# Changing how a graph-and-FFN kernel drains its last two row tiles

**Profile.** How to read it: one execution, slowest core, us unless ns; L and a number is a source line. 1 busy time by engine, 2 the same in 40 slices (tenths; PEclk the granted TensorE clock), 3 DMA queues, 4 the chain that set the end, 5 groups by cost and what they waited for, 6 DMA issues and landing times.

```text
span 1270.9 us, 21444 instructions
## 1 busy us (share of the span) xinstructions
PE 1227.0 (97%) x6372; PEld 1034.0 (81%) x6372; DVE 1103.4 (87%) x2943; ACT 681.0 (54%) x888; POOL 770.7 (61%) x590
## 2 busy tenths in 40 slices
PE   4699999999999999999999999999999999999995
PEld 3488888888888888888888888888888888888883
DVE  8978889888888888888888888888888888888873
ACT  3335555555555555555555555555555555555543
POOL 6556555666666655666666655666666655666542
PEclk9799999999999999999999999999999999999997
DMA  6212222222232222222222222222222222222101
GB/s 239 87 51 90 83 82 80 83 79 101 85 101 83 89 80 82 83 82 100 83 95 85 95 81 82 84 80 96 84 99 83 94 85 83 84 82 95 59 34 37
DMA packets 39959, 109.97 MB, mean 87 GB/s; under 512 B 12428, under 2 KB 13516, under 8 KB 39926
## 3 DMA queue, kind: packets, MB, share of 16 engines
q1 hardware_dynamic: 26022, 89.03, 19.1%
q0 software_dynamic: 13904, 20.55, 6.0%
HBM read 89.48 MB, written 41.00 MB: 103 GB/s over the span
## 4 chain that ended last, share of the span: by engine, by line
PE 94%; DVE 4%; issue 1%; POOL 1%; ACT 0%; DVEq 0%; POOLq 0%; ACTq 0%
PE ps_z L1065 68%; PE ps_q L1098 6%; PE ps_t L1076 6%; PE ps_t L1087 5%; PE ps_q L1107 3%; PE ps_q L1108 3%; PE ps_a L1022 3%; DVE in_tile L689 1%; DVE shared L723 0%; DVE shared L733 0%; POOL xt_r L423 0%; DVE ln_st L768 0%; DVE ln_st L771 0%; POOL shared L431 0%; DVE shared L693 0%
## 5 line engine op out<-in xcount | busy, mean ns | idle before, releaser
L1065 PE MATMUL ps_z<-w_hi,yt_hi 128*128 128x512 f32 x1264 | 494.3, 391 | 2.4 <-DVE yt_lo L886 2.4
L1065 PE MATMUL ps_z<-w_lo,yt_hi 128*128 128x512 f32 x1264 | 495.5, 392 | 0.0
L1065 PE MATMUL ps_z<-w_hi,yt_lo 128*128 128x512 f32 x1264 | 495.4, 392 | 0.0
L416 POOL TENSOR_TENSOR gn_r<-shared,in_tile 128x1024 fp32r<-128x1024 f32 x79 | 190.6, 2413 | 415.1 <-issue 302.4
L553 ACT CAST yt_hi<-ps_t 128x1024 fp32r<-128x1024 f32 x79 | 80.1, 1014 | 432.9 <-PE ps_t L1076 432.9
L1065 PEld LDWEIGHTS ps_z<-w_hi,yt_hi 128*128 128x128 f32 x1264 | 237.9, 188 | 55.0 <-DVE yt_lo L886 2.8
L1065 PEld LDWEIGHTS ps_z<-w_lo,yt_hi 128*128 128x128 f32 x1264 | 238.1, 188 | 49.4
L1065 PEld LDWEIGHTS ps_z<-w_hi,yt_lo 128*128 128x128 f32 x1264 | 238.0, 188 | 47.2
L431 POOL TENSOR_TENSOR shared<-shared 128x1024 f32<-128x1024 f32 x79 | 189.9, 2404 | 18.4 <-ACT shared L558 18.4
L423 POOL TENSOR_TENSOR xt_r<-shared,xt_r 128x1024 fp32r<-128x1024 f32 x79 | 190.1, 2406 | 7.5 <-ACT shared L573 7.5
L880 DVE SCALAR_TENSOR_TENSOR shared<-ps_a,dinv,shared 128x1024 f32<-128x1024 f32 x79 | 101.4, 1283 | 53.0 <-PE ps_a L1022 53.0
(11 more groups left out here) (178 smaller groups left out, 1685.4 us busy)
## 6 DMA issues: line engine op xcount, KB each, us to landing
shared<-in_x SPq DMA_DIRECT2D x78, 512.0 KB, 3.3
out<-shared SPq DMA_DIRECT2D x78, 512.0 KB, 2.6
shared<-in_L_gnn_W SPq DMA_DIRECT2D x8, 512.0 KB, 4.0
shared<-in_x,idx_src POOLq DMA_INDIRECT x79, 3.5
g_dinv<-dinv_dram,idx_dinv POOLq DMA_INDIRECT x79, 2.8
shared<-in_L_ffn_U SPq DMA_DIRECT2D x1, 1024.0 KB, 7.1
shared<-in_L_ffn_V SPq DMA_DIRECT2D x1, 1024.0 KB, 11.3
shared<-in_L_gnn_b SPq DMA_DIRECT2D x1, 512.0 KB, 4.4
```

The source lines that it names most:

```text
L416: pool.tensor_tensor(gn_r[:, :], gn_t, gn_hi_t.bitcast(F32), ALU.subtract).then_inc(gn_lo, 1)
L1065: mm = pe.matmul(ps_z[:, h * H2:(h + 1) * H2], y_part, w_part, start=(k == 0 and part == 0), stop=last)
```

**Old kernel.**

| | before |
|---|---|
| median of three runs | 1274.34 us |
| the profiled execution's own time | 1273.31 us |
| span in the profile | 1270.9 us |
| TensorE matmul busy | 1227.0 us, 97% |
| VectorE busy | 1103.4 us, 87% |
| GpSimd busy | 770.7 us, 61% |
| ScalarE busy | 681.0 us, 54% |
| mean granted TensorE clock | 0.988 |
| last matmul of the products with W ends | 1244.75 us |
| last VectorE operation (the result of tile 78) starts | 1267.19 us |

**Reference program.**

```python
x = x + relu(segment_sum((layernorm(x) @ W)[src] * norm, dst) + b)   # x is 10000 x 1024 float32, W 1024 x 1024
P = layernorm(x) @ U1                 # 1024 -> 256
H = gelu(P @ V1 + b1)                 # 256 -> 64
x = x + (H @ U2) @ V2 + b2            # 64 -> 256 -> 1024
```

**Change tried.** For the last tile (78), VectorE adds the bias inside `ps_z` in two halves and then takes relu and residual in one operation a half; ScalarE's relu and GpSimd's residual of that tile fall away. For the last two tiles (77 and 78) the low part of the transposed rows is subtracted by VectorE straight from PSUM, and ScalarE's second copy and GpSimd's subtraction fall away. Tile 78 is normalised, turned (into `ps_a`), split (into a part of `w_lo`, as `xt_end`), added up and stored in halves of 512 columns, and its FFN uses `ps_z` instead of `ps_q`. TensorE's program gets 14 spare matmuls of 512 columns, whose results nobody reads, between the arrival of tile 78's `x1_t` and its transposes. VectorE's result of tile 76 moves from step 78 into step 79, behind the coefficients of tile 78.

```diff
@@ -41,6 +41,7 @@
     BIG = 1000.0
     ROOT = -256.0 / 3.0
     LINKS = 8
+    IDLE = 14
     CUTS = (16, 31, 31, 48, 48)
     EARLY = ((18, 31, 31, 48, 48), (15, 21, 37, 46, 48), (10, 27, 30, 44, 48))
     WIN = 4
@@ -193,6 +194,8 @@
         ps_t = ctx.enter_context(nc.psum_tensor("ps_t", [P, D], F32))
         ps_q = ctx.enter_context(nc.psum_tensor("ps_q", [P, D], F32))
         h_t = ps_q[0:FF, H2:H2 + P]
+        xt_end = w_lo[:, 0:2, :].rearrange("p a d -> p (a d)").rearrange("p (k c n) -> p k c n", c=2, n=P)
+        h_end = ps_z[0:FF, H2:H2 + P]
         dinv_dram = nc.dram_tensor("dinv_dram", [P * NT, 1], F32, kind="Internal").ap()
@@ -220,6 +223,8 @@
         h_one = sem("h_one")
         gn_hi, gn_lo, h_gelu, h_hi = sem("gn_hi"), sem("gn_lo"), sem("h_gelu"), sem("h_hi")
+        end_biased, end_normal, end_turned, end_high, end_low_ready, end_out, end_q = (
+            sem(n) for n in ("end_biased", "end_normal", "end_turned", "end_high", "end_low_ready", "end_out", "end_q"))
         x_in = [sem(f"x_in{j}") for j in range(B)]
         g_in = [sem(f"g_in{j}") for j in range(B)]
         d_in = [sem(f"d_in{j}") for j in range(B)]
@@ -258,6 +263,9 @@
         def exists(m, j):
             return not isinstance(m, int) or 0 <= number(m, j) < NT
+
+        def ends(m, j, n):
+            return isinstance(m, int) and NT - n <= number(m, j) < NT
         def wait(eng, s, value):
@@ -310,6 +318,12 @@
             def store(m, j):
                 rows = LAST if isinstance(m, int) and number(m, j) == NT - 1 else P
+                if isinstance(m, int) and number(m, j) == NT - 1:
+                    for h in range(2):
+                        cols = slice(h * H2, (h + 1) * H2)
+                        sp.wait_ge(end_out, h + 1)
+                        sp.dma_start(out[bass.ds(number(m, j) * P, rows), cols], x1_t[0:rows, j, cols]).then_inc(out_done[j], 16)
+                    return
                 sp.wait_ge(out_ready, number(m, j) + 1)
                 sp.dma_start(out[bass.ds(number(m, j) * P, rows), :], x1_t[0:rows, j, :]).then_inc(out_done[j], 16)
@@ -321,7 +335,7 @@
             steps(sp, step)
             for j in range(B):
-                sp.wait_ge(out_done[j], 16 * len(range(j, NT, B)))
+                sp.wait_ge(out_done[j], 16 * (len(range(j, NT, B)) + (j == (NT - 1) % B)))
             sp.wait_ge(dinv_out, 16)
@@ -466,10 +480,10 @@
                 def step(m, j):
                     tm, tj = tile(m, j, -1)
-                    if exists(tm, tj):
+                    if exists(tm, tj) and not ends(tm, tj, 1):
                         residual(tm, tj)
                     tm, tj = tile(m, j, -2)
-                    if exists(tm, tj):
+                    if exists(tm, tj) and not ends(tm, tj, 2):
                         low_transposed(tm, tj)
                     tm, tj = tile(m, j, 1)
                     if over and exists(tm, tj):
@@ -569,8 +583,11 @@
                 t = number(m, j)
                 act.wait_ge(xT_ps, t + 1)
                 wait(act, h_ps, t)
-                act.copy(xt_r[:, :, 0, :], ps_t[:, :].rearrange("p (k n) -> p k n", k=KC))
-                act.copy(xt_t, ps_t[:, :]).then_inc(xT_ready, 1)
+                ins = act.copy(xt_r[:, :, 0, :], ps_t[:, :].rearrange("p (k n) -> p k n", k=KC))
+                if ends(m, j, 2):
+                    ins.then_inc(xT_ready, 1)
+                if not ends(m, j, 2):
+                    act.copy(xt_t, ps_t[:, :]).then_inc(xT_ready, 1)
             def hidden_parts(m, j):
@@ -593,14 +610,63 @@
                 act.copy(h_a[0:FF, :], h_t)
                 act.copy(h_b[0:FF, :], h_t).then_inc(h_hi, 1)
+            def end_normalise(m, j):
+
+                t = number(m, j)
+                act.wait_ge(f_coef, t + 1)
+                wait(act, xT_ps, t)
+                for h in range(2):
+                    cols = slice(h * H2, (h + 1) * H2)
+                    act.activation(x1n_t[:, cols], x1_t[:, j, cols], ACT.Identity, bias=f_bi[:, j, :],
+                                   scale=f_sc[:, j, :]).then_inc(end_normal, 1)
+
+            def end_transposed():
+
+                for h in range(2):
+                    ks = slice(h * KC // 2, (h + 1) * KC // 2)
+                    act.wait_ge(end_turned, h + 1)
+                    act.copy(xt_end[:, ks, 0, :], ps_a[:, h * H2:(h + 1) * H2].rearrange("p (k n) -> p k n", n=P)).then_inc(end_high, 1)
+
+            def end_parts(m, j):
+
+                t = number(m, j)
+                act.wait_ge(h_ps, t + 1)
+                act.wait_ge(h_summed, t)
+                act.copy(h_lo[:, :], ps_z[FF:P, 0:2 * P]).then_inc(h_parts, 1)
+
+            def end_hidden(m, j):
+                t = number(m, j)
+                act.wait_ge(h_summed, t + 1)
+                act.activation(h_end, h_sum[:, :], ACT.Gelu_apprx_tanh, bias=b1_t[FF:P, :], scale=1.0).then_inc(h_gelu, 1)
+
+            def end_hidden_high(m, j):
+                t = number(m, j)
+                act.wait_ge(h_gelu, t + 1)
+                act.wait_ge(q_ps, t)
+                act.copy(h_a[0:FF, :], h_end)
+                act.copy(h_b[0:FF, :], h_end).then_inc(h_hi, 1)
+
             def step(m, j):
+                if isinstance(m, int) and number(m, j) >= NT:
+                    final, other = divmod(NT - 1, B), divmod(NT - 2, B)
+                    if number(m, j) == NT:
+                        end_normalise(*final)
+                        end_transposed()
+                        hidden_parts(*other)
+                        hidden(*other)
+                        hidden_high(*other)
+                        end_parts(*final)
+                    else:
+                        end_hidden(*final)
+                        end_hidden_high(*final)
+                    return
                 order = [(1, high_part), (-2, hidden_parts), (-1, normalise), (-2, hidden), (-2, hidden_high), (2, high_rows),
                          (2, own_rows), (0, relu), (-1, transposed)]
                 if isinstance(m, int) and number(m, j) == -1:
                     order = [(1, high_part), (2, high_rows), (2, own_rows)]
                 for shift, what in order:
                     tm, tj = tile(m, j, shift)
-                    if exists(tm, tj):
+                    if exists(tm, tj) and not (what is relu and ends(tm, tj, 1)):
                         what(tm, tj)
             act.wait_ge(b1_in, 32)
@@ -851,6 +917,54 @@
                 dve.wait_ge(z_ps, t * 2 + h + 1)
                 dve.tensor_tensor(z_t[:, cols], ps_z[:, cols], b_all[:, cols], ALU.add).then_inc(z_biased, 1)
+            def end_bias(m, j):
+
+                t = number(m, j)
+                dve.wait_ge(out_done[j], m * 16)
+                for h in range(2):
+                    cols = slice(h * H2, (h + 1) * H2)
+                    dve.wait_ge(z_ps, t * 2 + h + 1)
+                    dve.tensor_tensor(ps_z[:, cols], ps_z[:, cols], b_all[:, cols], ALU.add).then_inc(end_biased, 1)
+                    dve.wait_ge(end_biased, h + 1)
+                    ins = dve.scalar_tensor_tensor(x1_t[:, j, cols], ps_z[:, cols], 0.0, x_t[:, j, cols], ALU.max, ALU.add)
+                ins.then_inc(x1_ready, 1)
+
+            def end_low_near(m, j):
+
+                dve.wait_ge(xT_ready, number(m, j) + 1)
+                dve.tensor_tensor(xt_r[:, :, 1, :], ps_t[:, :].rearrange("p (k n) -> p k n", k=KC),
+                                  xt_r[:, :, 0, :].bitcast(F32), ALU.subtract).then_inc(xT_lo, 1)
+
+            def end_low():
+
+                for h in range(2):
+                    ks = slice(h * KC // 2, (h + 1) * KC // 2)
+                    dve.wait_ge(end_high, h + 1)
+                    ins = dve.tensor_tensor(xt_end[:, ks, 1, :], ps_a[:, h * H2:(h + 1) * H2].rearrange("p (k n) -> p k n", n=P),
+                                            xt_end[:, ks, 0, :].bitcast(F32), ALU.subtract)
+                ins.then_inc(end_low_ready, 1)
+
+            def end_sum(m, j):
+
+                t = number(m, j)
+                dve.wait_ge(h_parts, t + 1)
+                dve.wait_ge(h_gelu, t)
+                dve.tensor_tensor(h_half[:, :], ps_z[0:FF, 0:2 * P], h_lo[:, :], ALU.add).then_inc(h_halves, 1)
+                dve.wait_ge(h_halves, t + 1)
+                dve.tensor_tensor(h_sum[:, :], h_half[:, 0:P], h_half[:, P:2 * P], ALU.add).then_inc(h_summed, 1)
+
+            def end_hidden_low(m, j):
+                dve.wait_ge(h_hi, number(m, j) + 1)
+                dve.tensor_tensor(h_a[FF:P, :], h_end, h_a[0:FF, :].bitcast(F32), ALU.subtract).then_inc(h_ready, 1)
+
+            def end_result(m, j):
+
+                dve.wait_ge(end_normal, 2)
+                for h in range(2):
+                    cols = slice(h * H2, (h + 1) * H2)
+                    dve.wait_ge(end_q, h + 1)
+                    dve.tensor_tensor(x1_t[:, j, cols], ps_z[:, cols], x1_t[:, j, cols], ALU.add).then_inc(end_out, 1)
+
             def add_bias_0(m, j):
```

(59 more changed lines are left out.)

**Predicted.** TensorE bounds the kernel until 1244.75 us, then tile 78's chain of single operations. Its low part 7.3 us earlier, FFN about unchanged, half a microsecond of clock against the store's tenths: 1274.34 less 7.3 gives 1267.0 us, range 1265.3 to 1269.5.

**Outcome.** The kernel now needs 0.69% less time.

The changed kernel takes 1265.7 us (median of four runs, 1265.4 to 1266.39); the kernel before took 1274.22 us in the same comparison. The ratio is 0.9931, with a 95% interval of 0.9919 to 0.9944: 8.5 us less. The profiled execution took 1265.53 us, with a span of 1263.7 us.

The account below looks back on a forecast made before the run.

Parts of the forecast that it names:

- x1 of tile 78 at 1246.5 us, 2.5 us earlier: Drain, tile 78: bias, relu and residual as four VectorE operations of about 0.70 us bring x1 at 1246.5 instead of 1248.99.
- VectorE's queue binds next and gives the low part near 1253.9: Drain, after tile 78's coefficients (1249.9): 3.9 us of queued VectorE work puts its low part near 1253.9, before at 1261.13.
- From the low part to the last sum 7.0 to 7.5 us: Tile 78's FFN at the drain's end: 7.3 us before, now in halves but sharing ScalarE and VectorE with tile 77's.
- The spare matmuls are worth up to 1 us, half of it counted: TensorE before tile 78's transposes: spare matmuls may lift the clock, 0.67 between 1250 and 1255, worth up to 1 us.
- The store of tile 77, now close ahead of the last, gives back some tenths: End of the drain: tile 77's store comes close ahead of the last store and costs some tenths of a microsecond.
- 7.3 us off the median, 1267.0 us: Whole kernel: 7.3 us taken off 1274.34 us gives 1267.0 us, with 1265.3 to 1269.5 expected to hold it.
- The way to the other side, stalls from the longer code: Drain: longer straight-line code could stall an engine over 9 us, time near 1277 us; slower had chance 0.02.

**Why the prediction was right, and where it was off.**

The main cause of the gain: the change shortened the chain of operations that one last tile, number 78, runs through after its product with W. Counted from the end of that product to the last VectorE operation it took 23.7 us before (24.5 in a second trace) and 15.2 us after; the measured gain is 8.5 us. Three parts carry it, and each was undone alone. With ScalarE's relu and GpSimd's residual put back for this tile the kernel took 1268.2 us instead of 1265.7. With its low part put back to ScalarE's copy and GpSimd's subtraction it took 1268.1 us. With its FFN put back into the PSUM banks of tile 77's FFN it took 1270.9 us. These sum to more than the gain (2.5, 2.4 and 5.2 us), since they aren't independent. The banks held nothing up in the kernel before: there tile 77's result was ready at 1259.71 and tile 78's low part only at 1261.13. They bind once the low part is early: with shared banks it lay ready at 1253.57 us and its product started at 1259.29, behind tile 77's result.

TensorE's clock is the fourth part. With the 14 spare matmuls left out the kernel took 1266.7 us, 1.0 us more. It can't have made the gain by itself: 42 spare matmuls added to the old drain brought 1.2 us in the median, and 4.2 us in the best of ten runs. But it stands inside the other numbers too, as the profiled executions show. With shared banks TensorE's groups in the chain ran at 1.2 instead of 2.4 GHz and took 2.5 us more, half of the 5.2; with the old low part two groups took 0.7 us more each. With the old relu and residual the clock stayed at 1.00 to the last matmul, and its 2.5 us are the operations alone.

Not tried alone were the halves, tile 77's low part on VectorE and the moved result of tile 76; what each is worth is open.

- **x1 of tile 78 at 1246.5 us, 2.5 us earlier.** Right: VectorE's last piece ended at 1246.54, where GpSimd's had ended at 1248.99. Undoing it cost 2.5 us.
- **VectorE's queue binds next and gives the low part near 1253.9.** Right in part: VectorE ran without a gap from 1249.74 to 1253.44, 3.7 us where 3.9 were summed, and TensorE started tile 78's product at 1253.49. But the normalisation in halves took 1.52 us where 1.24 were put, and ScalarE's high copies ended at 1252.71, just as VectorE came to the half that needed them; TensorE had tile 77's product until 1253.35. Each of the three engines came free within 0.1 us of the point where tile 78 needed it, so a shorter queue of VectorE alone would have brought next to nothing. (1253.9 is 7.2 us before 1261.13; the prediction has 7.3.)
- **From the low part to the last sum 7.0 to 7.5 us.** This step missed: it took 6.8 us (1253.44 to 1260.23), in spite of 0.7 us in which tile 78's product waited for ScalarE. It took 7.3 us before (1261.13 to 1268.42), with TensorE at 1.2 GHz for its last four matmuls (2.08 us with their tails; now 1.19 us at 2.4 GHz). The halves gained nothing, as tile 77's result held VectorE until 1259.03. What was missed is the clock: without the spare matmuls this step took 7.5 us, inside the range.
- **The spare matmuls are worth up to 1 us, half of it counted.** This term was too small. The granted clock stayed at 1.00 to the last matmul. Leaving the 14 out cost 1.0 us in the median, with overlapping runs, and 1.3 us in the drain of the traces: 0.7 ahead of the low part and 0.7 behind it.
- **The store of tile 77, now close ahead of the last, gives back some tenths.** Not settled. From the last VectorE operation to the device time there are 5.3 to 6.0 us in the four executions in which tile 77's store comes close ahead of the last, and 4.5 to 5.4 us in four in which it comes earlier. That fits some tenths, but the ranges overlap.
- **7.3 us off the median, 1267.0 us.** The sum mixed two things: durations of one profiled execution and the median of the timed runs. The profiled execution of before was a short one: 1273.31 us against a median of 1274.22, and a span of 1270.9 us, where the other executions of it had 1271.1 to 1274.0. The two profiled executions differ by 7.8 us, the medians by 8.5, so 0.7 of the 1.2 us that the forecast lacked come from this. The time came out at 1265.7 us, 1.3 below the forecast and only 0.4 above the low end of the range.
- **The way to the other side, stalls from the longer code.** Nothing of it: the gaps between instructions in the changed drain are a few hundredths of a microsecond where no wait is due.

The clock is told by rows: after TensorE had idled for 4.0 us in the kernel without spare matmuls, the granted clock was 0.50, and eight matmuls of 256 columns took 2.06 instead of 1.21 us. After TensorE had been busy from 1252.5 to 1255 us it was 0.81 in the next 2.5 us. The Trainium skill, TensorE: Matmul & The Clock Gate, section "What's actually happening", says that the throttled state is the default and that activity releases it; the trace agrees, with 1.00 and 0.50 as the levels.

**What to carry to other kernels.**

In the drain of a pipeline the engine balance of the steady state no longer holds: look which operations the last tile runs through one after the other, give them to the engine that is fastest for them (here the residual's 1024 columns took VectorE two pieces of 0.69 us with the relu included, and GpSimd 2.35 us without it), and check that the last two tiles, now closer together, share neither buffers nor banks. That second point cost more here, when it alone was undone, than any single operation (5.2 us, half of it through the clock), though banks held nothing up in the slower drain before. Before a sum of durations is set against a median, compare the profiled execution's span with those of the timed runs, and ask which clock it had in the stretch in question.

**What the runs showed of the hardware that was not expected.**

A small VectorE operation can be held up by a long one of GpSimd. The answer for one line of the kernel before, with minimum, median and maximum in ns:

```profile
L835 DVE TENSOR_TENSOR h_all<-h_two x79: 287/289/291, 97.8 to 1263.6; 64x128 f32<-64x128 f32 x79
```

This sum of two SBUF operands took at most 0.291 us in all 79 cases there, and 1.69 us in the run in which GpSimd subtracted tile 78's low part meanwhile; it ended at 1256.63, just behind GpSimd's at 1256.48. The VectorE operation ahead of it, with one operand in PSUM, took its usual 0.42 us beside the same GpSimd operation. The kernel before has a smaller case in its last tile's layernorm. A 128x1 operation with two SBUF inputs, 0.21 us in the median, starts just ahead of the end of GpSimd's subtraction, and ends with it (1251.31 and 1251.29 us):

```profile
1248.95 2.34 POOL L423 TENSOR_TENSOR xt_r<-shared,xt_r 128x1024 fp32r<-128x1024 f32 x1
...
1250.97 0.34 DVE L629 SCALAR_TENSOR_TENSOR ln_a<-ln_y,ln_v 128x1 f32<-128x1 f32 x1
```

The Trainium skill, SBUF — State Buffer, section "Terms", says that VectorE and GpSimd share a port pair under a lock held for the whole instruction; the GPSIMD Engine Reference, section "1. Specifications", names VectorE instructions with two SBUF inputs among those in conflict. These traces agree with both, with 1.4 us lost in the larger case; no run here took the GpSimd operation away and left all else.

The clock also differed between executions of one unchanged kernel: in the same stretch of its drain (1257.5 to 1260 us) it was 0.80 in one trace and 0.50 in the other:

```profile
1257.50:1260.00 2.50, 0.95 (x3) 0.23 (x1) 1.23 (x1) 1.20 (x2) 1.22 (x1) 0.80 0.01 3
```

```profile
1257.50:1260.00 2.50, 2.06 (x6) 1.15 (x4) 0.40 (x1) 1.93 (x2) 0.10 (x1) 0.50 0.00 0
```

TensorE had done the same work in both, 3.7 us of transposes and products without a gap (1254.77 to 1258.45, and 1255.89 to 1259.57). What decided between them is open.
